# GpSimd's long elementwise work reordered and held behind VectorE's normalise and split, in a four-layer graph network

**Profile.** How to read it: one execution, slowest core, us unless ns; L and a number is a source line. 1 busy time by engine, 2 the same in 40 slices (tenths; PEclk the granted TensorE clock), 3 DMA queues, 4 the chain that set the end, 5 groups by cost and what they waited for, 6 DMA issues and landing times.

```text
span 508.8 us, 8330 instructions; the slowest of 8 cores (505.1 to 508.8 us)
## 1 busy us (share of the span) xinstructions
PE 452.9 (89%) x2962; PEld 356.6 (70%) x2962; DVE 361.4 (71%) x820; ACT 304.1 (60%) x621; POOL 116.9 (23%) x105
## 2 busy tenths in 40 slices
PE   7658999898899999999998799999789989999990
PEld 6645665566788876989876556666578867889880
DVE  2659878666659665677868987887665974658876
ACT  5148989775365335547565798997444423655642
POOL 1000201002455630110326500000249540001101
PEclk9959999899999999999999999999999999999996
DMA  8889889978600200005188476910700000000002
GB/s 209 266 251 250 209 215 251 234 210 245 209 0 2 62 2 0 1 2 185 26 220 225 123 219 163 260 53 1 227 2 1 1 0 1 1 0 2 0 1 82
DMA packets 31352, 56.12 MB, mean 110 GB/s; under 512 B 2176, under 2 KB 12416, under 8 KB 31232
## 3 DMA queue, kind: packets, MB, share of 16 engines
q1 hardware_dynamic: 31312, 55.60, 40.4%
HBM read 44.06 MB, written 15.73 MB: 117 GB/s over the span
## 4 chain that ended last, share of the span: by engine, by line
PE 68%; DVE 14%; ACT 5%; issue 5%; DMA 4%; SPq 1%; POOL 1%; POOLq 0%; DVEq 0%; ACTq 0%
PE bank L780 11%; PE bank L918 10%; PE bank L757 9%; PE bank L907 7%; PE bank L950 6%; PE bank L736 6%; PE bank L721 3%; PE bank L739 3%; PE bank L680 3%; PE bank L838 2%; DVE xn L1344 2%; PE bank L852 2%; DVE masked L1516 2%; PE bank L802 2%; DMA stk<-qk_parts 2%
## 5 line engine op out<-in xcount | busy, mean ns | idle before, releaser
L1516 DVE CUSTOM_DVE_ANT_0 masked<-bank,mask 128x512 f32<-128x512 f32 x128 | 85.6, 686 | 33.7 <-PE bank L907 32.0
L1170 ACT ACTIVATE probs<-masked,nmax 128x512 f32<-128x512 f32 x128 | 91.9, 719 | 29.4 <-DVE nmax L1516 29.3
L918 PE MATMUL bank<-ident,probs 128*128 128x128 f32 x512 | 79.9, 280 | 6.6 <-ACT probs L1170 2.8
L918 PEld LDWEIGHTS bank<-ident,probs 128*128 128x128 f32 x512 | 61.8, 143 | 26.1 <-issue 14.1
L907 PE MATMUL bank<-stk 128*128 128x512 f32 x128 | 62.8, 495 | 13.0 <-DMA stk<-qk_parts 7.9
L1405 DVE TENSOR_TENSOR hid_lo<-hid_z_cat,hid_hi 128x512 fp32r<-128x512 f32 x48 | 38.0, 795 | 39.3 <-ACT hid_z_cat L1080 31.0
L1162 ACT ACTIVATE pT<-bank 128x512 f32<-128x512 f32 x80 | 46.9, 586 | 8.3 <-PE bank L918 7.0
L907 PEld LDWEIGHTS bank<-stk 128*128 128x128 f32 x128 | 25.0, 197 | 35.8 <-issue 20.9
L1693 POOL TENSOR_SCALAR ve<-mv 128x4 f32<-128x4 f32 x16 | 3.9, 246 | 170.8 <-DVE mv L1331 170.5
L950 PE MATMUL bank<-pT,vn 128*32 128x256 f32 x512 | 40.4, 393 | 2.7 <-DVE ag L1556 2.7
L1072 ACT ACTIVATE hid_hi<-hid_z_cat,vectors 128x512 fp32r<-128x512 f32 x32 | 23.2, 724 | 32.3 <-PE bank L780 31.6
(11 more groups left out here) (167 smaller groups left out, 1061.8 us busy)
## 6 DMA issues: line engine op xcount, KB each, us to landing
stk<-qk_parts SPq DMA_DIRECT2D x64, 256.0 KB, 6.8
qk_parts<-pT SPq DMA_DIRECT2D x8, 512.0 KB, 8.0
qk_parts<-adjT_raw SPq DMA_DIRECT2D x8, 512.0 KB, 5.5
adjT_raw<-in_adj_turned SPq DMA_DIRECT2D x4, 1024.0 KB, 11.5
v_lo<-whole_V SPq DMA_DIRECT2D x4, 1024.0 KB, 12.2
probs<-in_adj SPq DMA_DIRECT2D x2, 1024.0 KB, 12.6
pT<-in_adj SPq DMA_DIRECT2D x2, 1024.0 KB, 12.5
res<-in_x SPq DMA_DIRECT2D x4, 512.0 KB, 9.6
```

The source lines that it names most:

```text
L918: last = pe.transpose(bank[:, k * P:(k + 1) * P], PR[:, t % PROBS, k * P:(k + 1) * P], ident[:, :])
L1170: act.activation(PR[:, i % PROBS, :], SM[:, i % MASKED, :], ACT.Exp, scale=-1.0, bias=NMAX[:, i % MASKED:i % MASKED + 1], accum_out=RS[:, ...
L1516: dve.tensor_tensor_reduce(SM[:, i % MASKED, :], banks[4 + i % SCORE_BANKS][:, :], MASK[s][:, b, :], -float(HD) ** -0.5, 3.0e38, ALU.add, ...
```

**Timings so far.**

| | before |
|---|---|
| time, median of 3 runs | 516.12 us (513.25 to 516.63) |
| profiled execution: its own time | 510.7 us |
| profiled execution: span of the slowest core | 508.8 us (cores 505.1 to 508.8) |
| PE busy | 452.9 us, 89% |
| DVE (VectorE) busy | 361.4 us, 71% |
| ACT (ScalarE) busy | 304.1 us, 60% |
| POOL (GpSimd) busy | 116.9 us, 23% |
| chain that ended last, by engine | PE 68%, DVE 14%, ACT 5%, issue 5%, DMA 4%, POOL 1% |

**Task.**

```python
x = layernorm(x + attention(x, adj))                       # layer 0: 8 heads, masked by adj, output matrix Wo
h = (1 + eps1) * x + adj @ x                               # layer 1
x = layernorm(x + relu(h @ W1 + b1) @ W2 + b2)             # 512 hidden columns
h = eps2 * x + adj @ x                                     # layer 2
x = layernorm(x + silu(rmsnorm(h @ V1 + c1) * w) @ V2 + b) # 1024 hidden columns
xn = layernorm(x) * gamma + beta                           # layer 3
L = I - D_out^-1/2 adj D_in^-1/2
x = layernorm(x + softplus(xn @ W_self + (L @ xn) @ W_neigh))
```

**Change tried.** The order of GpSimd's work in the loop over the pairs changes, and three waits on `dve_xl`, the signal of VectorE's `x_lo` of a layer and slot, are put in front of its long operations. `bias` of layer 1 is done for slot 1 first, and `degrees` of slot 0 stands ahead of both; `bias` of layer 2, slot 0, moves behind both halves of `down_lo` of layer 2. The counting signal `pool_res` follows the new order of the biases. In the first pair `v1_lo` stands behind the wait for slot 1 of layer 1; in the second it stays ahead of `rstd` of slot 0.

```diff
--- before.py
+++ after.py
@@ -403,7 +403,7 @@
         dve_log = signal("dve_log", [(s, part) for s, part in soft_parts if s])
 
 
-        pool_res = signal("pool_res", [(L, s) for L in (1, 2) for s in SLOTS], ahead=[(0, s) for s in SLOTS])
+        pool_res = signal("pool_res", [(1, 1), (1, 0), (2, 0), (2, 1)], ahead=[(0, s) for s in SLOTS])
         pool_var = signal("pool_var", norms)
         pool_rstd = signal("pool_rstd", norms)
         pool_sum = signal("pool_sum", [0])
@@ -1766,21 +1766,24 @@
                     if it == 1:
                         split_lo(w_up[1][1][:, :, :], w_up[1][1][:, :, :].bitcast(F32), w_up[1][0][:, :, :], w1_hi, w1_lo)
                     rstd(it, 0, 0)
+                    pool.wait_ge(*dve_xl.at(it, (0, 0)))
                     down_lo(it, 1)
                     rstd(it, 0, 1)
-                    bias(it, 1, 0)
                     degrees(it, 0)
                     bias(it, 1, 1)
+                    bias(it, 1, 0)
                     degrees(it, 1)
                     if it > 1:
                         v1_lo(it)
                     rstd(it, 1, 0)
+                    pool.wait_ge(*dve_xl.at(it, (1, 0)))
                     down_lo(it, 2, 0)
-                    bias(it, 2, 0)
                     rstd(it, 1, 1)
+                    pool.wait_ge(*dve_xl.at(it, (1, 1)))
                     if it == 1:
                         v1_lo(it)
                     down_lo(it, 2, 1)
+                    bias(it, 2, 0)
                     bias(it, 2, 1)
                     if it == 1:
```

**Forecast.** PE was taken to bound the graph layers, with VectorE and GpSimd mattering where PE waits for them. Gains of 9.1 us less 1.5 us given back made net 7.6 us: 508.0 us, range 504.0 to 512.5.

**Effect.** New time over old: 0.9839, so faster.

The changed kernel takes 506.12 us (median of 4 runs, 504.39 to 506.94); the kernel before, run beside it, 516.38 us. The ratio is 0.9839 with a 95% interval of 0.9803 to 0.9875: 8.3 us less, between 6.5 and 10.2. One of the four executions of the kernel before was slow (538.85 us) and stands in its median, while the ratio is of fast executions alone and so is not the quotient of the two medians. The predicted time was 508.0 us, the range 504.0 to 512.5, and the chance given to faster by over 1% was 0.79.

A forecast was written before the change was run, and what follows sets the result against it.

The forecast's parts named there:

- Layer 0, slot 1: Late normalisation delays the hidden split and adjT; all 2.07 us comes back in each pair, 4.1 us in all.
- Layer 0, slot 0, second pair: Normalisation collides with GpSimd's work only in the second pair; removing that gains 1.70 us.
- Layer 1, slot 0: Normalisation feeds smaller gaps of PE; an estimated gain of 1 us per pair, 2 us.
- Layer 1, slot 1: In the second pair, 1.34 us of PE's idle time behind the split comes back.
- Given back: First pair's 4.55 us V1 split, now later, should fall on the SBUF-only sum before the mean square; estimated cost 1.5 us.
- The way to a slower kernel named in the prediction: Held GpSimd work delays variance roots and degrees and stalls hidden splits; 14.2 us cost against 9.1, about 521 us.
- the moved bias additions: They collide with VectorE's work too, but there is slack before their users; no size given.

**Why the prediction was right, and where its terms were off.**

The main cause of the 8.3 us (6.5 to 10.2): VectorE's normalisation of a slot stood still while a long GpSimd operation ran, 3.46 us instead of 1.38, and PE waited behind it. With GpSimd's bias additions of layers 1 and 2 and its splits of W2 and V2 cut to 16 of 256 columns, in the old order and without the new waits, the kernel was 12 us faster (ratio 0.976); with the new order but without the waits it was 2.4 us slower (ratio 1.0047), and with the waits but the old order 4.7 us faster (0.9908). What counts is that the two do not overlap, however that is done.

- The kernel was forecast at 508.0 us, from 9.1 us of gains on PE's idle time less 1.5 us given back. It measured 506.12 us, 8.3 us less by the ratio, against 8.1 forecast. Direction and mechanism held; the sizes of single terms did not. By the rows the gains were some 11 us and what was given back 3.6: both were forecast about 2 us too small, and that these errors cancel is luck.
- Layer 0, slot 1: forecast 2.07 us in each pair, all that the normalisation was stretched by. Measured 2.02 and 1.95 us between the neighbour sums of the two slots, on all eight cores. This was 4 of the 9.1 us, and it came within 0.1 us because both of PE's gaps there (1.47 and 1.27 us) hang on that normalisation.
- Layer 0, slot 0, second pair: forecast 1.70 us, PE's idle time before the row. From the start of the output projection to the neighbour sums, core 3 went from 3.69 to 1.64 us, so 2.05 us; the eight cores took 2.54 to 3.73 us before and 1.64 after, 1.75 us less in the mean.
- Layer 1, slot 0: forecast 2 us for both pairs. Measured 1.48 and 0.62 us, 2.1 together, but not as forecast: with the waits in the old order it was 1.48 us in each pair, and the new order lost 0.86 of them in the second pair to a late variance root.
- Layer 1, slot 1, mis-sized: forecast 1.34 us in the second pair and nothing in the first. Measured 2.25 and 0.88 us. The forecast took one gap of PE and left out the gap of 1.06 us shortly before it, which hung on the same stalled normalisation, and in the first pair the split of slot 1, which ran 2.10 us instead of 1.21 behind a bias addition.
- Given back, mis-sized: the V1 split moved behind the wait was expected to fall on the sum in front of the mean square, an estimate of 1.5 us. It did: the sum took 3.82 us instead of 0.69, and the stage grew by 2.42 us. Half of the cores then paid again: after 2.25 us without work the granted clock of PE went to 0.50 (1.2 GHz) for some 3 us, and it was 11.3 us instead of 9.75 to the next mean square. With the V1 split put back in front of the wait, the stage was 2.16 us shorter, no core had the lower clock there, and the kernel took 0.978 of the time before (500.03 against 512.60 us). So the term was 3 us, not 1.5; why four cores and not the others had the lower clock stays open.
- The way to a slower kernel named in the prediction, late variance roots and stalls that fall elsewhere, to 521 us, came in part in the changed kernel too. In the second pair VectorE idled 1.24 us for the root of layer 1, slot 0, behind the V1 split, which cost 0.86 us; the forecast had no term for it. A hidden split beside the moved bias additions took 2.56 us instead of 0.69, and PE did not wait for it, as the forecast had it. Without the waits the same root was as late, a normalisation met two GpSimd operations and took 4.52 us, and PE's waits of up to 2.84 us were followed by the lower clock on five of eight cores. The waits keep the stalls away, not the late root.

The stalls have the form that the Trainium skill states on its page "SBUF — State Buffer", section "Who interferes with whom": VectorE in a two-port mode contends with GpSimd for a shared pair of SBUF ports, the first holds it for its whole instruction and the other "fully blocks"; a VectorE instruction with two inputs in SBUF contends with a GpSimd instruction that reads SBUF; one with at most one SBUF input, outside those modes, does not. The traces agree: the normalisation (3.46 us), the split with two SBUF inputs (2.10 us instead of 1.21) and the sum (3.82 us instead of 0.69) stood until GpSimd's operation ended, while operations with one input in PSUM kept their 0.69 us beside the bias additions, and VectorE's row sum of adjacency (one SBUF input) took 2.28 us beside a V2 split and 2.25 without.

**What to carry to other kernels.**

Where a VectorE group takes far longer than its own form does elsewhere, lay GpSimd's timeline beside it: a stall counts as busy time, and no wait shows it. Put GpSimd's long SBUF work next to VectorE work that reads PSUM or that nobody waits for, and split the question by place, since the same operation is free at one point and costs its full length at another: here the V1 split was worth 3 us by one line. A new order of such work without something that holds it in place can lose what it gains, because everything behind an earlier layer moves and meets other operations. And a wait in front of long work protects what runs before it, not what is queued behind it: look for short results, here a variance root, that now stand behind a long operation.

**What the runs showed of the hardware.**

- With work in line on both engines, they took turns within one group: in the kernel with the new order and no waits, the four blocks of a normalisation met two GpSimd operations in a row; the first block took 1.50 us, the second 2.45 us and the last two 0.40 each, as the second GpSimd operation started 0.12 us before the second block. So VectorE's four blocks did not go through as one.
- GpSimd is held up too: a bias addition of 2.39 us took 3.40 us when VectorE's two `hidden_lo` of 1.29 us had started just before it. A degree product of 0.20 us took 1.15 us beside the split of slot 1.
- An idle time of PE of 2.25 to 2.28 us, in the midst of dense work, was followed by the lower clock on four of eight cores and by none on the other four; with the waits alone it was five of eight. In the changed kernel with the V1 split early no core had it there, as in the kernel before. With the new order and no waits, idle times of 2.61 to 2.65 and 2.84 us in the second pair were followed by it on five cores. The Trainium skill's page "TensorE: Matmul & The Clock Gate", section "What's actually happening", describes a gate that gives the array 1.2 GHz after idle time and 2.4 GHz in activity; the trace has these two levels, 0.50 and 1.00.
